# Attention with its query and key parts kept in SBUF: three groups of 128 features, one copy per head, values projected in the opening

**Profiler page.** The page is one execution under the profiler, slowest core; times in us unless marked ns, Lnnn a source line. Parts: engine busy times, 40 slices in busy tenths (PEclk is TensorE's granted clock), DMA queues, the critical chain, the costliest instruction groups (busy, mean ns, idle before and its releaser), DMA issues. The chain is left out here.

```text
span 1483.5 us, 23729 instructions
## 1 busy us (share of the span) xinstructions
PE 1214.9 (82%) x7664; PEld 669.9 (45%) x7664; DVE 798.4 (54%) x1747; ACT 667.7 (45%) x935; POOL 298.5 (20%) x476
## 2 busy tenths in 40 slices
PE   4748999999995699947455799999999997399993
PEld 3332333333355588821223133333334567288882
DVE  2747888888854100046475788888884113500003
ACT  3513666666662233226043266666667322043430
POOL 4450011111000344320027001100110100234431
PEclk9976999999996799978678599999999997599997
DMA  6040111111001466410213011111100002256655
GB/s 101 18 143 22 32 30 31 29 32 32 22 2 43 139 194 184 156 48 4 60 43 141 30 33 34 33 32 31 29 27 1 33 0 85 91 153 200 200 182 162
DMA packets 66851, 106.24 MB, mean 72 GB/s; under 512 B 20124, under 2 KB 40228, under 8 KB 66532
## 3 DMA queue, kind: packets, MB, share of 16 engines
q1 hardware_dynamic: 59572, 90.94, 20.3%
q0 software_dynamic: 7040, 13.90, 3.5%
q10 hardware_dynamic: 176, 0.59, 0.1%
HBM read 82.43 MB, written 22.68 MB: 71 GB/s over the span
## 5 line engine op out<-in xcount | busy, mean ns | idle before, releaser
L668 DVE TENSOR_REDUCE arena<-PS 128x1 f32<-128x512 f32 x768 | 491.2, 684 | 108.0 <-PE PS L534 105.1
L614 ACT ACTIVATE arena<-PS 128x1024 f32<-128x1024 f32 x384 | 391.2, 1023 | 184.6 <-PE PS L544 183.4
L534 PE MATMUL PS<-arena 96*128 96x512 bf16 x768 | 305.2, 407 | 65.6 <-DMA arena<-qparts 26.3
L544 PE MATMUL PS<-arena 99*128 99x512 bf16 x768 | 232.3, 385 | 3.0 <-ACT arena L614 1.5
L556 PE MATMUL PS<-arena 128*32 128x256 f32 x3072 | 207.1, 387 | 0.1
L534 PEld LDWEIGHTS PS<-arena 96*128 96x128 bf16 x768 | 72.6, 98 | 295.7 <-DVE arena L668 203.9
L1075 DVE TENSOR_TENSOR arena<-PS,arena 128x384 f32<-128x384 f32 x34 | 19.0, 558 | 304.3 <-PE PS L1016 304.3
L1016 PE MATMUL PS<-arena 128*128 128x192 f32 x816 | 141.6, 330 | 1.6 <-DVE arena L1075 1.6
L1016 PEld LDWEIGHTS PS<-arena 128*128 128x128 f32 x816 | 131.7, 190 | 12.8 <-issue 12.8
L556 PEld LDWEIGHTS PS<-arena 128*32 128x32 f32 x3072 | 80.5, 109 | 116.3 <-ACT arena L614 56.8
L635 POOL TENSOR_TENSOR arena<-arena,ones 128x8 bf16<-128x8 f32 x48 | 9.7, 202 | 575.7 <-DVE arena L673 575.7
(11 more groups left out here) (169 smaller groups left out, 1137.6 us busy)
## 6 DMA issues: line engine op xcount, KB each, us to landing
arena<-in_moe_w SPq DMA_DIRECT2D x68, 576.0 KB, 4.0
kparts<-arena SPq DMA_DIRECT2D x24, 192.0 KB
qparts<-arena SPq DMA_DIRECT2D x24, 192.0 KB
arena<-kparts SPq DMA_DIRECT2D x48, 96.0 KB
arena<-qparts SPq DMA_DIRECT2D x48, 96.0 KB
arena<-yrows SPq DMA_DIRECT2D x12, 384.0 KB, 5.7
arena<-in_moe_b SPq DMA_DIRECT2D x34, 96.0 KB, 4.4
arena<-kparts SPq DMA_DIRECT2D x48, 64.0 KB
```

The costliest lines, as they stand in the source:

```text
L534: pe.matmul(PS[:, SQ_BANK[x % 2][half], :], KQ[1][s][0:KA, qb * P:(qb + 1) * P], KQ[0][s][0:KA, half * 512:(half + 1) * 512], start=True, ...
L544: last = pe.matmul(PS[:, 2 + 2 * (x % 2) + half, :], KQ[0][s][:, kb * P:(kb + 1) * P], KQ[1][s][:, half * 512:(half + 1) * 512], start=Tru ...
L614: act.activation(PR[:, x % 8, :].rearrange("p (a b) -> p a b", a=2), PS[:, 2 + 2 * (x % 2):4 + 2 * (x % 2), :], ACT.Exp).then_inc(sem("k_t ...
L668: v.tensor_reduce(MH[:, s, qb, half:half + 1], PS[:, SQ_BANK[x % 2][half], :], AX, ALU.max).then_inc(sem("max_part"), 1)
```

**Starting point.**

| | us |
|---|---|
| time, median of 3 runs | 1478.86 (1477.9 to 1490.93) |
| the profiled execution, its own time | 1485.61 |
| its span | 1483.5 |
| PE busy | 1214.9 (82%) |
| DVE busy | 798.4 (54%) |
| ACT busy | 667.7 (45%) |
| POOL busy | 298.5 (20%) |
| TensorE clock, mean granted, as a share of the full one | 0.903 |

**Task.**

```python
q = jnp.einsum('bsd,dhe->bshe', x, Wq) + bq
k = jnp.einsum('bsd,dhe->bshe', x, Wk) + bk
v = jnp.einsum('bsd,dhe->bshe', x, Wv) + bv
scale = 1.0 / jnp.sqrt(jnp.float32(HD))          # HD = 16
z = jnp.einsum('bqhd,bkhd->bhqk', q * scale, k)
a = jax.nn.softmax(z, axis=-1)
o = jnp.einsum('bhqk,bkhd->bqhd', a, v)
return jnp.einsum('bqhd,hde->bqe', o, Wo) + bo
```

**Change tried.** Queries and keys of one attention (384 features) are projected as three groups of 128 features instead of four of 96. ScalarE takes the high part from PSUM with the bias, VectorE subtracts it from PSUM, ScalarE takes the middle part, and the low part is subtracted by GpSimd for two jobs of three and by VectorE for the third. The parts stay in SBUF, on 128 partitions; the DRAM tensors `QK` are gone, and `load_head` copies each head's 16 features from SBUF into its slot, six DMAs a head, with the terms in another order of rows. The scale of the scores moves into the exponential. The projection of V moves from the projection phase into the opening of the loop phase, its result is evacuated by ScalarE, its bias is added where the context is turned (`copy_cx`), and GpSimd adds `bo` after its first values and maxima. `scores_q` takes the three banks in turn, with one exception in 16, and in a pair of steps all four of its matmuls stand before `values`, the first one before `scores_k`. SyncE's part of the loop is unrolled.

```diff
 
-        q32 = at([DH, 4, G], F32, os_at)
-        r32 = at([DH, 4, G], F32)
+        r32 = at([P, 8, G], F32, os_at)
         assert cur[0] <= mark
         CXT = at([DH, DC, T], F32, mark)
         PR = at([P, 8, S], F32, mark)
-        parts = at([DH, 2, 3, DC, T], BF16, mark)
-
-        QK = [[dram(f"{n}parts{l}", [NH, 3, HD, S], BF16) for n in "kq"] for l in range(2)]
+        parts = at([P, 3, 3, T], BF16)
 
         XROWS = [dram(f"xrows{l}", [T, D], F32) for l in range(2)]
...
-        NJ = 4 * NG
+        NJ = 3 * NG
 
         def job(j):
-            return 2 * (j // 8) + j % 2, j // 2 % 2, j // 4 % 2
+            return 2 * (j // 6) + j % 2, j // 2 % 3
+
+        def lo_on_dve(j):
+            return j % 3 == 2
 
...
-                    pe.wait_ge(sem("qk_evac"), j - 7)
+                    pe.wait_ge(sem("qk_rest"), j - 7)
                 project(j, True)
                 if j % 4 == 3:
                     for i in range(j - 3, j + 1):
                         project(i, False).then_inc(sem("qk_projected"), 1)
-            for b in range(NB):
-                if b < 4:
-                    pe.wait_ge(sem("qk_evac"), NJ - 4)
-                else:
-                    pe.wait_ge(sem("v_evac"), b - 3)
-                for k in range(DC):
-                    last = pe.matmul(PS[:, b % 4, 0:D], XN[:, k, b * P:(b + 1) * P], wv[l][:, k, :],
-                                     start=k == 0, stop=k == 1)
-                last.then_inc(sem("v_projected"), 1)
+
+        def project_v(pe, l, b):
+            if b >= 4:
+                pe.wait_ge(sem("v_evac"), b - 3)
+            for k in range(DC):
+                last = pe.matmul(PS[:, 2 + b % 4, 0:D], XN[:, k, b * P:(b + 1) * P], wv[l][:, k, :], start=k == 0, stop=k == 1)
+            last.then_inc(sem("v_projected"), 1)
+
...
         def qkv_dve(v, l):
             for j in range(NJ + 1):
                 if j < NJ:
-                    g, qk, ch = job(j)
-                    v.wait_ge(sem("qk_projected"), j + 1)
-                    if j >= 4:
-                        v.wait_ge(sem("qk_rest"), j - 3)
-                    o = C96[("bk", "bq")[qk] + str(l)] + ch
-                    v.tensor_scalar(q32[:, j % 4, :], PS[0:DH, j % 8, :], c96[:, o:o + 1], (1.0, HD ** -0.5)[qk],
-                                    ALU.add, ALU.mult).then_inc(sem("qk_evac"), 1)
-                if j >= 1:
-                    v.wait_ge(sem("qk_hi"), j)
-                    if j >= 5:
-                        v.wait_ge(sem("qk_lo"), j - 4)
-                    v.tensor_tensor(r32[:, (j - 1) % 4, :], q32[:, (j - 1) % 4, :], part(j - 1, 0), ALU.subtract).then_inc(sem("qk_rest"), 1)
-            for b in range(NB):
-                v.wait_ge(sem("v_projected"), b + 1)
-                o = ROW[f"bv{l}"]
-                v.tensor_tensor(VC[:, b // 8 * HEADS:(b // 8 + 1) * HEADS, b % 8, :], heads(PS[:, b % 4, 0:D]), heads(rows[:, o:o + D]),
-                                ALU.add).then_inc(sem("v_evac"), 1)
-
...
         def qkv_act(act, l):
             for j in range(NJ + 1):
                 if j < NJ:
-                    act.wait_ge(sem("qk_evac"), j + 1)
-                    act.activation(part(j, 0), q32[:, j % 4, :], ACT.Copy).then_inc(sem("qk_hi"), 1)
+                    act.wait_ge(sem("qk_projected"), j + 1)
+                    act.activation(part(j, 0), PS[:, j % 8, :], ACT.Identity, bias=qk_bias(l, j)).then_inc(sem("qk_hi"), 1)
                 if j >= 1:
                     act.wait_ge(sem("qk_rest"), j)
-                    act.activation(part(j - 1, 1), r32[:, (j - 1) % 4, :], ACT.Copy).then_inc(sem("qk_mid"), 1)
+                    act.activation(part(j - 1, 1), r32[:, (j - 1) % 8, :], ACT.Copy).then_inc(sem("qk_mid"), 1)
 
         def qkv_pool(pool, l):
             pool.wait_ge(sem("ln_scaled"), NB)
...
-            o = ROW[f"bo{l}"]
-            for b in range(NB):
-                last = pool.tensor_tensor(H[:, b, :], H[:, b, :], rows[:, o:o + D], ALU.add)
-            last.then_inc(sem("bo_added"), 1)
+                if not lo_on_dve(j):
+                    pool.wait_ge(sem("qk_mid"), j + 1)
+                    pool.tensor_tensor(part(j, 2), r32[:, j % 8, :], part(j, 1), ALU.subtract).then_inc(sem("qk_lo_pool"), 1)
 
         def qkv_sp(sp, l):
-            for b in range(B):
-                for ch in range(DC):
-                    sp.wait_ge(sem("qk_lo"), 4 * (2 * b + ch + 1))
-                    h0 = b * HEADS + 6 * ch
...
-        QK_STORED = 16 * 2 * 3
-
...
+        def load_head(sp, head):
+            b, h = head // HEADS, head % HEADS
+            jobs = 6 * b + (4 if h < 4 else 6)
+            sp.wait_ge(sem("qk_lo_pool"), jobs - jobs // 3)
+            sp.wait_ge(sem("qk_lo_dve"), jobs // 3)
+            for qk in range(2):
+                f = HD * h + (0 if qk else D)
+                src = parts[f % P:f % P + HD, f // P, :, b * S:(b + 1) * S]
+                row = 0
+                for n in range(3):
+                    t = 3 - n
+                    a = src[:, n:n + 1].broadcast_to([HD, t, S]) if qk else src[:, 0:t]
+                    sp.dma_start(KQ[qk][head % 4][row:row + t * HD, :], a).then_inc(sem(f"kq_{head % 4}"), 16)
+                    row += t * HD
 
         NV = 8 * NH
         ALEAD, BLEAD = 16, 2
-        SQ_BANK, SQ_BACK = ((0, 1), (6, 1)), ((4, 2), (4, 2))
+        SQ_BANK = (0, 1, 6, 0, 1, 6, 0, 1, 6, 0, 1, 6, 0, 1, 6, 1)
+
+        def sq_slot(x, half):
+            n = (2 * x + half) % 16
+            return SQ_BANK[n], next(back for back in range(1, 16) if SQ_BANK[(n - back) % 16] == SQ_BANK[n])
 
...
-                n, back = 2 * x + half, SQ_BACK[x % 2][half]
+                n = 2 * x + half
+                bank, back = sq_slot(x, half)
                 if not (isinstance(i, int) and 64 * i + n < back):
                     pe.wait_ge(sem("max_part"), 64 * i + n - back + 1)
-                pe.matmul(PS[:, SQ_BANK[x % 2][half], :], KQ[1][s][0:KA, qb * P:(qb + 1) * P],
+                pe.matmul(PS[:, bank, :], KQ[1][s][0:KA, qb * P:(qb + 1) * P],
                           KQ[0][s][0:KA, half * 512:(half + 1) * 512], start=True, stop=True).then_inc(sem("sq_done"), 1)
 
...
 
-            pe.wait_ge(sem("qk_evac"), NJ)
-            pe.wait_ge(sem("v_evac"), NB)
+            pe.wait_ge(sem("qk_rest"), NJ)
             for a in range(ALEAD):
                 for half in range(2):
                     scores_q(0, a, half)
+                if a < 2:
+                    project_v(pe, l, 2 * a)
+                    project_v(pe, l, 2 * a + 1)
+                elif a < ALEAD - BLEAD:
+                    project_v(pe, l, a + 2)
+                if a == ALEAD - BLEAD:
+                    pe.wait_ge(sem("v_evac"), NB)
                 if a >= ALEAD - BLEAD:
                     scores_k(0, a - (ALEAD - BLEAD))
 
@@ -569,19 +576,19 @@
                 for x in range(0, 32, 2):
                     more_k = v0 is None or v0 + x + BLEAD < NV
                     more_q = v0 is None or v0 + x + ALEAD < NV
+                    if more_q:
+                        scores_q(i, x + ALEAD, 0)
                     if more_k:
                         scores_k(i, x + BLEAD)
                     if more_q:
-                        scores_q(i, x + ALEAD, 0)
                         scores_q(i, x + ALEAD, 1)
                     if more_k:
                         scores_k(i, x + BLEAD + 1)
                     if more_q:
                         scores_q(i, x + ALEAD + 1, 0)
+                        scores_q(i, x + ALEAD + 1, 1)
                     values(i, x)
                     values(i, x + 1)
-                    if more_q:
-                        scores_q(i, x + ALEAD + 1, 1)
 
             steps(pe, body)
 
...
 
-            for n in ("00", "01", "10", "11"):
-                act.wait_ge(sem("qk_stored" + n), QK_STORED)
+            for b in range(NB):
+                act.wait_ge(sem("v_projected"), b + 1)
+                act.activation(VC[:, b // 8 * HEADS:(b // 8 + 1) * HEADS, b % 8, :], heads(PS[:, 2 + b % 4, 0:D]), ACT.Copy)\
+                   .then_inc(sem("v_evac"), 1)
             steps(act, body)
             evac(NV // 32 - 1, 3)
             for j in range(4):
-                copy_cx(act, j)
+                copy_cx(act, l, j)
 
...
             pool.wait_ge(sem("vs_zeroed"), 1)
+            split_max(0, 0)
             pool.wait_ge(sem("v_evac"), NB)
-            for h in range(2):
-                copy_values(0, h)
-                split_max(0, h)
+            copy_values(0, 0)
+            split_max(0, 1)
+            copy_values(0, 1)
+            o = ROW[f"bo{l}"]
+            for b in range(NB):
+                last = pool.tensor_tensor(H[:, b, :], H[:, b, :], rows[:, o:o + D], ALU.add)
+            last.then_inc(sem("bo_added"), 1)
 
...
         def attn_sp(sp, l):
 
...
-
             def max_row(i, h):
                 sp.wait_ge(sem("max_turned"), 4 * i + h + 1)
```

(128 more changed lines are left out.)

2 lines of the change are left out of this document (1 added, 1 removed).

**Estimate beforehand.** Bounds: in the openings GpSimd's subtractions, value projections and the DRAM round trip; in the loop TensorE and VectorE waiting in turn. Openings 58 us plus loops 35 us: 1479 - 93 = 1386 us, 8 times in 10 between 1362 and 1420.

**After the run.** The edit saved 6.8% of the run time.

The changed kernel takes 1383.11 us (median of 4 runs, 1377.12 to 1384.11) where the kernel before takes 1481.23 (median of 4, 1477.9 to 1490.93; the 1478.86 of the table before the change is the median of the first three of them). The ratio is 0.9319, with a 95% interval from 0.9266 to 0.9372: about 101 us less by the ratio, 98 by the medians. The profiled execution took 1384.11 us, its span is 1382.3 us against 1483.5, and the mean granted clock 0.921 against 0.903.

A forecast was written before the change was run, and what follows sets the result against it.

The forecast's parts named there:

- the openings: Opening of each attention: without store and reload, first scores start near 78 us, 29 us earlier; two attentions: 58 us.
- The values in the opening: Opening: the value projections (8.45 us of TensorE) move under 32 reductions of 0.68 us and so cost nothing.
- The loop: Loops: half of VectorE's 0.40 us wait per pair goes, 0.2 us x 88 pairs x 2 attentions = 35 us.
- The other half of the mechanism: Loop: three scores are ready before the values, so VectorE should keep working through them; part of the 35 us.
- take the rest: Loop: TensorE, close behind VectorE, takes the half of VectorE's 0.40 us wait that is not counted as gain.
- Nothing after the last maxima moves: After the last maxima of each attention: no change in time, so no gain or loss counted there.
- The way to the other side: Loop: six copies over 16 us a head, waiting 3 us for 48 heads, 144 us, about 1530 us; slower 0.04.

**Why the prediction was right, and which term was mis-sized.**

**The total.** Forecast were 1386 us (1362 to 1420) and 93 us gained: 58 in the openings of the two attentions, 35 in their loops, nothing elsewhere. Measured were 1383.11 us and 98 us between the medians. Between the two profiled executions, 101 us apart, the openings give 68 us, the loops 39, the earlier start of the first projection 1, and the other phases take 7 back. So both gains were larger than forecast, and a small loss that was not forecast brings the total close.

**The main cause: the openings, 68 of the 101 us.** They are shorter because the parts no longer go to DRAM and back in slow, narrow DMAs, the values are projected between the first scores and no longer ahead of them, and there are fewer projection jobs. Forecast were 29 us per attention, with the first scores of the maxima at 78 instead of 107 us; measured were 71.65 us, and 34 us less from first projection to first scores in both attentions (54.9 to 20.7, 54.6 to 20.7). This is the term that was mis-sized. The prediction had the split parts done near 74 us and put four more behind them for the first head's copy, as if the scores waited for both. The parts were done at 73.12 us, but the scores waited neither for the last of them nor for a copy. TensorE waits for the last subtraction from PSUM by VectorE, done at 71.6 us, and the first heads' copies, which need only the first four jobs, had been under way since 63.75 us and landed in 2.7 us each at the median. GpSimd's subtractions took 1.15 us and not the 1.53 of the forecast; the opening did not hang on them.

What the 34 us are made of, a ladder of kernels shows, by the time from first projection to first scores in the first and second attention. The kernel before takes 54.9 and 54.6 us. With only its DMA shapes made wide it takes 41.7 and 42.5 (13 and 12 less). The changed kernel with its values projected before the scores takes 34.0 and 32.9 (8 and 10 less, for twelve jobs of 128 features instead of sixteen of 96 and no round trip), and with the values between the scores 20.7 and 20.7 (13 and 12 less). These steps depend on their order: in the kernel before the values were projected while the stores ran, and moving them alone would hardly have brought the scores forward before the stores ended, which no run tried.

**Why the round trip was so dear.** The prediction named the way of the parts to DRAM and back as what bounds the opening, with its wait of 13 us, and gave no reason for its length. It was a stream of stores, issued from 66.8 to 97.4 us, that kept only part of the DMA engines busy. The window of the kernel before from 67 to 97 us (columns: window, length, busy us and count of PE, PEld, DVE, ACT and POOL, granted clock, DMA share, GB/s):

```profile
67.00:97.00 30.00, 20.87 (x88) 15.26 (x84) 21.30 (x36) 12.66 (x21) 27.29 (x29) 0.89 0.37 135
```

The DMA share was 0.37 at 135 GB/s, and every store had 6 heads as its outermost dimension. 6 of 16 is 0.375. With the round trip put back into the changed kernel and 8 heads outermost the share stood at 0.5 and about 200 GB/s; with 128 rows outermost it reached 0.9 and over, at up to 387 GB/s, and these two kernels took 1416.6 and 1396.9 us. The kernel before with 96 rows outermost in its stores and 16 in its loads took 27 us less than as it was. So taking the round trip out, all else as in the changed kernel, is worth 14 us against a wide one and 33 against a narrow one. The Trainium skill, DMA: Bandwidth & Descriptors, in the section Rules for kernel authors ("Use all 16 engines"), states that an outermost dimension smaller than 16 confines a DMA to at most that many engines, a leading repeat of c copies included; the shares 0.37, 0.50 and over 0.9 for 6, 8 and 128 agree.

**The values in the opening.** Forecast: they cost nothing there, under 32 reductions. Projected before the scores they made the kernel 18 us slower (1401.1 us); put between the scores they add 0.9 us to the stretch from first to last score. So they are hidden as forecast. Their size was read too small: the 8.45 us of the prediction are a row of 41 matmuls, and the values have 64, which took 13.7 us in the kernel before (2.87 and 10.85). There was room for them, so it cost nothing.

**The loop: 39 us, forecast 35.** The prediction counted half of VectorE's wait of 0.40 us per pair of steps, 0.2 us, for 88 pairs twice. Measured were 3.05 us a pair instead of 3.23, a little less than counted (32 us over the pairs), and 20 and 19 us per attention from first to last score; the 7 us beyond the pairs are not accounted for one by one. The loop's changes alone, on the kernel before, gained 33.5 us (26 to 41), so they need nothing of the opening. The bank that is reused after three reductions instead of two is shown to matter: with the old banks in the changed kernel the fourth score waited for the second one's reduction, an ordinary pair took 3.15 us as in the kernel before, and the kernel took 1408.3 us, 25 more. The other half of the mechanism, three scores ready before the values, is not shown: the new order alone left the ordinary pairs at 3.15 us, and the new banks with the old order were not tried. And TensorE does "take the rest": three pairs of four now take 2.84 us with no wait inside, and only the pair in which VectorE normalises a head takes longer, 3.73 us.

**The clock at the start of the loop.** The windows of the maxima's reductions alone, from the first scores of the kernel before (columns: window, length, busy us and count of the reductions, granted clock, DMA share, GB/s):

```profile
107.00:127.00 20.00, 18.00 (x28) 0.50 0.17 49
127.00:147.00 20.00, 13.13 (x22) 0.76 0.06 16
147.00:167.00 20.00, 16.37 (x26) 1.00 0.09 25
```

and, from the start of the loop, of the changed one:

```profile
92.00:112.00 20.00, 17.87 (x29) 1.00 0.17 22
112.00:132.00 20.00, 16.40 (x27) 1.00 0.32 41
```

Before, TensorE had idled from 94 to 107 us and then for 20 us had only scores that wait for reductions; its granted clock was 0.50 of full, the 1.2 GHz level, from 107 to 132 us, and the loop's first 20 us (from 127) had four reductions fewer than the next. In the changed kernel the first 20 us of the loop run at 1.00. The Trainium skill, TensorE: Matmul & The Clock Gate, Part 1 ("The HAM clock gate"), states that an idle TensorE falls to half its clock and that activity releases it; these rows agree. Little of the gain comes from this, though: the kernel before with only the loop's changes was at 0.50 from 106 to 131 us as well, and from first to last score it took only 1.4 and 0.7 us longer than the changed kernel. Nor does it take a long idle time. In the kernel before with wide DMAs the values were projected until half a us before the first scores at 92.7 us, and the clock still fell, to 0.50 from 97 to 118 us, in most of which TensorE had only scores that wait for reductions. No kernel was run with only the clock held up.

**"Nothing after the last maxima moves."** In the traces it moved by 7 us the wrong way over both attentions, of which 0.9 lies in the first loop's tail. The rest lies in phases that the change does not touch. From the last scores of the first attention to the next projection it took 346.8 us before and 351.6 after, but 347.1 in the changed kernel with the old banks, and from the last scores of the second to the end 356.2 and 358.3, but 351.2 in the kernel before with only the loop changed. So these phases differ by some us from one execution to the next, and the 7 us can be no more than that.

**The way to the other side**, copies from 16 partitions of SBUF that take over 16 us a head, did not come about: 24 DMAs for four heads were issued in 15.43 us, so 3.9 us a head, and each lands in 2.7 us at the median. They do keep the DMA engines busier for the same bytes: in the loop the share went from 0.11 to 0.24 at the same 30 GB/s.

**What to carry to other kernels.**

When a stage waits for a DMA, look first at how many of the 16 engines it keeps busy: a steady share near c/16 points to an outermost dimension of c in the access pattern, and a new layout of the scratch tensor may give a good part of what a rewrite would (27 of about 98 us here). When two engines alternate over a few PSUM banks, count after how many uses each bank comes back; one bank reused too early costs in every round, and a new order of the matmuls alone only moves the wait. When you estimate when a stage can start, ask for each of its inputs which piece it needs first, not when all of them are done. Put work where its engine stands idle and another one sets the pace, but only once the wait that hid it before is gone.

**What the runs showed of the hardware.**

- GpSimd's subtraction of a 96x512 tile took 1598 ns at the median (1144 at least) before, the 128x512 one 1154 ns (1147 to 1162) after: more partitions, less time. It is not the shape that cost. Beside VectorE's subtractions of two SBUF tiles (70 to 80 us) every one took 1593 to 1602 ns, and VectorE's own 972 to 980 ns where they take 674 at least; the last one, at 83.9 us, after VectorE's had ended, took 1144 ns. In the changed kernel VectorE subtracts from PSUM, and its 12 took 742 to 752 ns. That the two engines held each other up through their SBUF operands fits these rows; no run tried it by itself.
- Copies between SBUF and SBUF with 16 partitions on the source side used about twice the DMA engines' time of loads from DRAM: share 0.24 at 30 GB/s from 160 to 360 us of the changed kernel, and 0.12 at 32 GB/s in the same window with the heads loaded from DRAM in the same shapes. No slowdown was seen from it.
- After 4 us without a matmul (67.66 to 71.65 us) the granted clock was lower for a while, though TensorE had work again: it was 1.00 from 69 to 72 us, 0.73 and 0.71 in the windows from 72 to 74 and from 74 to 78 us, and 1.00 again from 78 us.
